# Moving the SBUF-only operations of a gated network to GpSimd and its output sums to VectorE

### What does this kernel compute?

```python
w_gu = dequant_fp4(gate_up_packed, gate_up_scales, 128)    # [2816, 512]
w_down = dequant_fp4(down_packed, down_scales, 128)        # [512, 1408]
gate_up = einsum("bsh,oh->bso", layernorm(x), w_gu)
gate, up = gate_up[..., :1408], gate_up[..., 1408:]
h = silu(gate) * up
y = einsum("bsi,hi->bsh", h, w_down)
x = x + y / sqrt(mean(y * y, axis=-1) + 1e-6)
```

### What was edited?

The product h (`multiply_h`) and its low part (`low_h`) are computed by GpSimd instead of VectorE. All four output products of a tile are scaled and summed by VectorE from PSUM; `down_part` and its two steps on ScalarE and GpSimd go. The output products run three tiles behind and stand one by one behind pairs of gate and up products, and `h_high` and `h_low` have three buffers. A tile's four gate products come before its four up products, and ScalarE makes silu behind the third pair. The points at which the ends of a batch are worked in move by one tile.

```diff
@@ -46,14 +46,14 @@
 XT_GROUPS = (22, 22, 23, 23, 25, 25, 26, 26)
 
 TILES_F = BATCH * FI
-LAG_F = 2
+LAG_F = 3
 Y_PAIRS = ST // 2
 
 
-SQUARE_AT = ((3, 0), (3, 1), (3, 3), (3, 5), (3, 7), (4, 1), (4, 3), (4, 5))
-EPS_AT = ((3, 4), (4, 0), (4, 2), (4, 7))
-RMS_AT = ((3, 5), (4, 1), (4, 4), (5, 0))
-FINISH_AT = ((4, 1), (4, 5), (5, 1), (5, 3), (5, 5), (6, 1), (6, 3), (6, 5))
+SQUARE_AT = ((4, 0), (4, 1), (4, 3), (4, 5), (4, 7), (5, 1), (5, 3), (5, 5))
+EPS_AT = ((4, 4), (5, 0), (5, 2), (5, 7))
+RMS_AT = ((4, 5), (5, 1), (5, 4), (6, 0))
+FINISH_AT = ((5, 1), (5, 5), (6, 1), (6, 3), (6, 5), (7, 1), (7, 3), (7, 5))
 
 
 class Ring:
@@ -1113,13 +1113,18 @@
 
     uses = []
     for n in range(TILES_F + LAG_F):
-        if n < TILES_F:
-            uses += [("gate_up", n, m) for m in range(2 * GROUPS)]
-        if n >= LAG_F:
-            done = n - LAG_F
-            if done % FI == 0 and done:
-                uses += [("y", done // FI - 1, q) for q in range(Y_PAIRS)]
-            uses += [("down", done, j) for j in range(KT)]
+        down = n - LAG_F
+        rows = [("y", down // FI - 1, q) for q in range(Y_PAIRS)] if down % FI == 0 and down else []
+        for m in range(0, 2 * GROUPS, 2):
+            if n < TILES_F:
+                uses += [("gate_up", n, m), ("gate_up", n, m + 1)]
+            if rows:
+                uses += rows[:2]
+                rows = rows[2:]
+                if rows:
+                    continue
+            if down >= 0:
+                uses += [("down", down, j) for j in ((0, 1) if down % FI == 0 and down and m == 2 else (m // 2,))]
     return uses + [("y", BATCH - 1, q) for q in range(Y_PAIRS)]
 
 
@@ -1130,11 +1135,10 @@
     uses = ffn_uses()
     ring = Ring(uses, SLOTS)
     X_SLOTS = 6
-    DOWN_SLOTS = 3
     out_tiles = out.rearrange("b (t p) f -> (b t) p f", p=P)
 
-    WHICH = (0, 0, 1, 1, 0, 0, 1, 1)
-    GROUP = (0, 1, 0, 1, 2, 3, 2, 3)
+    WHICH = (0, 0, 0, 0, 1, 1, 1, 1)
+    GROUP = (0, 1, 2, 3, 0, 1, 2, 3)
 
     ctx = ExitStack()
     with ctx:
@@ -1148,9 +1152,8 @@
         gate_b = sb("gate_b", [P, 2, SEQ])
         up_a = sb("up_a", [P, 2, SEQ])
         up_b = sb("up_b", [P, 2, SEQ])
-        h_high = sb("h_high", [P, 2, SEQ], f32r)
-        h_low = sb("h_low", [P, 2, SEQ], f32r)
-        down_part = sb("down_part", [P, DOWN_SLOTS, SEQ])
+        h_high = sb("h_high", [P, 3, SEQ], f32r)
+        h_low = sb("h_low", [P, 3, SEQ], f32r)
         yT = sb("yT", [P, KT, SEQ])
         y = sb("y", [P, ST, F])
         residual = sb("residual2", [P, 4, F])
@@ -1185,14 +1187,6 @@
         def wait_emptied(eng, use):
             eng.wait_ge(emptied[ring.bank[use]], ring.turn[use] + 1)
 
-        def added(n, j):
-
-
-            return (n // FI * (FI - 1) + n % FI - 1) * 2 + j // 2 + 1
-
-        def on_gpsimd(j):
-            return j % 2 == 1
-
         def x_slot(n, k):
             return (n // FI * KT + k) % X_SLOTS
 
@@ -1200,9 +1194,7 @@
             return consts_of["gu"](GROUP[m], n % FI + FI * WHICH[m])
 
         def part_of(n, m):
-            if WHICH[m]:
-                return up_a[:, n % 2] if m < 4 else up_b[:, n % 2]
-            return (gate_a if m < 4 else gate_b)[:, n % 2]
+            return ((gate_a, gate_b), (up_a, up_b))[WHICH[m]][GROUP[m] // 2][:, n % 2]
 
         def flat(slot):
             return psum[:, slot].rearrange("p a t -> p (a t)")
@@ -1218,7 +1210,7 @@
                 if use >= X_SLOTS:
 
                     before = use - X_SLOTS
-                    last = ("gate_up", before // KT * FI + FI - 1, (2, 3, 6, 7)[before % KT])
+                    last = ("gate_up", before // KT * FI + FI - 1, KT + before % KT)
                     sp.wait_ge(products_done, done(last))
                 sp.dma_start(x_parts[:, s].bitcast(f32), x_parts_scratch[c][:, :, k, :]).then_inc(x_loaded[s], 16)
 
@@ -1259,27 +1251,36 @@
                 nc.gpsimd.tensor_tensor(inv_rms[:, c % 2, r:r + 2], mean_square[:, c % 2, r:r + 2],
                                         minus_half[:, 0:2], ALU.pow).then_inc(inv_rms_ready, 1)
 
+            def multiply_h(n):
+                pool.wait_ge(silu_ready, n + 1)
+                pool.wait_ge(up_sum_ready, n + 1)
+                nc.gpsimd.tensor_tensor(up_a[:, n % 2], gate_a[:, n % 2], up_a[:, n % 2], ALU.mult
+                                        ).then_inc(h_ready, 1)
+
+            def low_h(n):
+                pool.wait_ge(h_high_ready, n + 1)
+                if n >= 3:
+                    pool.wait_ge(products_done, done(("down", n - 3, KT - 1)))
+                nc.gpsimd.tensor_tensor(h_low[:, n % 3], up_a[:, n % 2], h_high[:, n % 3].bitcast(f32), ALU.subtract
+                                        ).then_inc(h_low_ready, 1)
+
             for use in uses:
                 if use[0] == "gate_up":
                     _, n, m = use
-                    if m == 5:
+                    if m == 3:
                         wait_emptied(pool, use)
                         nc.gpsimd.tensor_tensor(gate_a[:, n % 2], gate_a[:, n % 2], gate_b[:, n % 2], ALU.add
                                                 ).then_inc(gate_sum_ready, 1)
+                    if m == 4 and n:
+                        low_h(n - 1)
                     if m == 7:
                         wait_emptied(pool, use)
                         nc.gpsimd.tensor_tensor(up_a[:, n % 2], up_a[:, n % 2], up_b[:, n % 2], ALU.add
                                                 ).then_inc(up_sum_ready, 1)
+                        multiply_h(n)
                     if n // FI and (n % FI, m) in RMS_AT:
                         inverse_rms(n // FI - 1, 2 * RMS_AT.index((n % FI, m)))
-                if use[0] == "down":
-                    _, n, j = use
-                    if on_gpsimd(j) and n % FI:
-                        wait_emptied(pool, use)
-                        if n % FI > 1:
-                            pool.wait_ge(y_added, added(n - 1, j))
-                        nc.gpsimd.tensor_tensor(yT[:, j, :], yT[:, j, :], down_part[:, added(n, j) % DOWN_SLOTS],
-                                                ALU.add).then_inc(y_added, 1)
+            low_h(TILES_F - 1)
             for q in range(Y_PAIRS):
                 inverse_rms(BATCH - 1, 2 * q)
 
@@ -1291,9 +1292,9 @@
 
             def round_h(n):
                 act.wait_ge(h_ready, n + 1)
-                if n >= 2:
-                    act.wait_ge(products_done, done(("down", n - 2, KT - 1)))
-                nc.scalar.activation(h_high[:, n % 2], up_a[:, n % 2], ACT.Copy).then_inc(h_high_ready, 1)
+                if n >= 3:
+                    act.wait_ge(products_done, done(("down", n - 3, KT - 1)))
+                nc.scalar.activation(h_high[:, n % 3], up_a[:, n % 2], ACT.Copy).then_inc(h_high_ready, 1)
 
             def square_y(c, r):
                 t = c * ST + r
@@ -1318,40 +1319,19 @@
                     _, n, m = use
                     if m % 2 == 0:
 
-                        if m == 0 and n >= 2:
-                            act.wait_ge(h_ready, n - 2 + 1)
-                        if m == 2 and n >= 2:
-                            act.wait_ge(h_low_ready, n - 2 + 1)
-                        if m == 4 and n >= 2:
-                            act.wait_ge(gate_sum_ready, n - 2 + 1)
-                        if m == 6 and n >= 2:
-                            act.wait_ge(up_sum_ready, n - 2 + 1)
+                        if n >= 2:
+                            act.wait_ge((h_ready, gate_sum_ready, h_low_ready, up_sum_ready)[m // 2], n - 2 + 1)
                         act.wait_ge(products_done, done(use))
                         nc.scalar.activation(part_of(n, m), flat(bank), ACT.Copy,
                                              scale=group_scale(n, m)).then_inc(emptied[bank], 1)
-                    if m == 4 and n:
+                    if m == 2 and n:
                         round_h(n - 1)
-                    if m == 7 and n < LAG_F:
+                    if m == 5:
                         silu(n)
                     if n // FI and (n % FI, m) in SQUARE_AT:
                         square_y(n // FI - 1, SQUARE_AT.index((n % FI, m)))
-                if use[0] == "down":
-                    _, n, j = use
-                    if on_gpsimd(j):
-                        act.wait_ge(products_done, done(use))
-                        if n % FI == 0:
-                            target = yT[:, j, :]
-                        else:
-                            number = added(n, j)
-                            target = down_part[:, number % DOWN_SLOTS]
-                            if number > DOWN_SLOTS:
-                                act.wait_ge(y_added, number - DOWN_SLOTS)
-                        nc.scalar.activation(target, flat(bank), ACT.Copy, scale=consts_of["down"](n % FI, j)
-                                             ).then_inc(emptied[bank], 1)
-                    if j == 1 and n + LAG_F < TILES_F:
-                        silu(n + LAG_F)
```

(54 more changed lines are left out.)

### What does the profiler show before the change?

The page is one execution under the profiler, slowest core; times in us unless marked ns, Lnnn a source line. Parts: engine busy times, 40 slices in busy tenths (PEclk is TensorE's granted clock), DMA queues, the critical chain, the costliest instruction groups (busy, mean ns, idle before and its releaser), DMA issues. The chain is left out here.

```text
span 1902.9 us, 20058 instructions
## 1 busy us (share of the span) xinstructions
PE 1639.5 (86%) x6342; PEld 864.8 (45%) x6342; DVE 1352.6 (71%) x1309; ACT 1062.2 (56%) x1187; POOL 1094.2 (58%) x550
## 2 busy tenths in 40 slices
PE   2999999999999999989999987588888888788774
PEld 2433334333333433333434332266666666666563
DVE  6267775667764667775566785268988898988986
ACT  2256764446663446664456762156666557567564
POOL 0037554556663555654556677037776776776775
PEclk7999999999999999999999988799999999999997
DMA  8201010123010132010022011470001110210201
GB/s 293 73 17 35 28 45 17 45 84 95 29 45 19 34 94 90 28 51 6 21 79 78 8 38 45 137 288 1 33 35 50 62 66 23 89 67 1 71 18 66
DMA packets 85060, 114.39 MB, mean 60 GB/s; under 512 B 12242, under 2 KB 45530, under 8 KB 84954
## 3 DMA queue, kind: packets, MB, share of 16 engines
q1 hardware_dynamic: 84954, 113.07, 17.8%
HBM read 70.59 MB, written 42.33 MB: 59 GB/s over the span
## 5 line engine op out<-in xcount | busy, mean ns | idle before, releaser
L593 POOL TENSOR_TENSOR part_sum<-part_sum,probs 128x1024 f32<-128x1024 f32 x192 | 453.7, 2363 | 243.4 <-ACT probs L702 231.0
L1444 PE MATMUL ffn_psum<-x_parts,w 128*128 128x512 f32 x1408 | 351.2, 403 | 124.0 <-DVE yT L1417 53.0
L698 ACT ACTIVATE probs<-score_psum 128x1024 f32<-128x1024 f32 x256 | 249.5, 1023 | 274.3 <-PE score_psum L1048 272.8
L1444 PEld LDWEIGHTS ffn_psum<-x_parts,w 128*128 128x128 f32 x1408 | 262.4, 191 | 211.7 <-DVE yT L1417 68.7
L827 DVE TENSOR_TENSOR probs<-probs,max_psum 128x1024 f32<-128x1024 f32 x256 | 299.1, 1209 | 61.5 <-PE max_psum L1066 49.0
L816 DVE TENSOR_TENSOR run_max<-score_psum,run_max 128x1024 f32<-128x1024 f32 x192 | 234.6, 1222 | 99.3 <-ACT probs L698 92.1
L1048 PE MATMUL score_psum<-qT,kT 64*128 64x512 f32 x1024 | 269.6, 643 | 31.4 <-DVE run_max L816 27.8
L702 ACT ACTIVATE probs<-probs 128x1024 f32<-128x1024 f32 x256 | 262.1, 1060 | 57.6 <-DVE probs L827 54.2
L1004 PE MATMUL general_psum<-probs,v 128*64 128x512 f32 x1024 | 238.0, 607 | 14.2 <-DVE x_out L860 8.1
L1267 POOL TENSOR_TENSOR gate_a<-gate_a,gate_b 128x1024 f32<-128x1024 f32 x44 | 109.7, 2492 | 207.0 <-DVE gate_b L1396 207.0
L589 POOL TENSOR_TENSOR part_sum<-probs 128x1024 f32<-128x1024 f32 x32 | 75.5, 2359 | 263.9 <-PE general_psum L1013 189.3
(11 more groups left out here) (105 smaller groups left out, 2105.2 us busy)
## 6 DMA issues: line engine op xcount, KB each, us to landing
x_parts_scratch<-x_parts SPq DMA_DIRECT2D x64, 256.0 KB, 2.8
x_parts<-x_parts_scratch SPq DMA_DIRECT2D x16, 1024.0 KB, 7.1
x_in<-in_L_attn_x_dram SPq DMA_DIRECT2D x48, 256.0 KB, 2.7
ffn_values<-stage SPq DMA_DIRECT2D x33, 256.0 KB, 3.4
w<-ffn_values SPq DMA_DIRECT2D x11, 768.0 KB, 19.5
residual<-in_L_attn_x_dram SPq DMA_DIRECT2D x32, 256.0 KB, 3.4
x_scratch<-x_out SPq DMA_DIRECT2D x32, 256.0 KB, 2.6
residual<-x_scratch SPq DMA_DIRECT2D x32, 256.0 KB, 4.0
```

Of the source, the lines that this page charges most:

```text
L593: nc.gpsimd.tensor_tensor(part_sum[:], part_sum[:], probs[:, c % 2, t], ALU.add).then_inc(part_sum_step, 1)
L698: nc.scalar.activation(probs[:, c % 2, t], score_psum[:, g % 2], ACT.Copy).then_inc(raw_done, 1)
L1444: last = nc.tensor.matmul(psum[:, bank, half, :], w[:, i, WHICH[m] * KT + k, :], x_parts[:, x_slot(n, k), part, half * NC:(half + 1) * NC] ...
```

### What were the times without the change?

| | before |
|---|---|
| median of 3 runs | 1902.77 us (1902.51 to 1904.71) |
| the profiled execution, its time | 1904.65 us |
| its span in the profile | 1902.9 us |
| TensorE (PE) busy | 1639.5 us, 86% |
| VectorE (DVE) busy | 1352.6 us, 71% |
| ScalarE (ACT) busy | 1062.2 us, 56% |
| GpSimd (POOL) busy | 1094.2 us, 58% |
| DVE / PE busy from 1690 to 1740 us, in the gated network | 44.24 / 41.46 us of 50 |

### What did the forecast say?

VectorE was taken to bound the gated network before, TensorE after, at 11.2 us a tile: 115 us gained over some 41 tiles, less 20 at batch ends, plus about 5 at the end, giving 1802 us (1784 to 1832, eight in ten).

### Faster or slower?

Faster: a run takes 4.7% less time than it did.

The changed kernel takes 1812.62 us, the median of 4 runs (1812.01 to 1814.34), against 1903.15 us for the kernel before in the same comparison: a ratio of 0.9525, 95% interval 0.9508 to 0.9541. The profiled execution spans 1811.1 us, 91.8 us less than before.

The account below looks back on a forecast made before the run.

Parts of the forecast that it names:

- VectorE bounds the tile, and two emptyings replace 3.15 + 2.20 us: Gated network, VectorE: multiplication and low part leave, two emptyings of 1.28 us come; eight emptyings, about 10 us a tile.
- GpSimd's join of up took 3.32 us: GpSimd, gated network: the join runs against VectorE's low part; counted at 2.4 us once no large SBUF-only operation remains there.
- TensorE then bounds the tile at 10.9 to 11.1 us: Gated network after the change: TensorE's 48 matmuls, at 0.23 us each, set the tile at 10.9 to 11.1 us.
- the ring of engines at 10.8: Three GpSimd operations of 2.4 us, silu at 1.05, one emptying each by ScalarE and VectorE: about 10.8 us a tile.
- 11.2 in all: Gated network: TensorE and the ring disturb each other a little, so a tile takes 11.2 us.
- 2.8 us in some 41 tiles, 115 us: Gated network: each of some 41 tiles gets 2.8 us shorter, 115 us gained in all.
- 20 us against it at the three batch ends: Three batch ends: 20 us lost to VectorE's small operations beside a fuller GpSimd and later loads of x.
- The end gives back 5: End of the kernel: about 5 us gained back against the allowance for the batch ends.
- The strongest other side: GpSimd pays 3.32 us for all four operations: 14.6 us a tile, kernel 1927 us; slower by over 0.2% given 0.04.

### Why was the prediction right, and where it was off?

The prediction was 1802 us, within 1784 to 1832, and faster; the kernel took 1812.62 us against 1903.15.

**The main cause.** In the kernel before, VectorE's two SBUF-only operations of a tile waited for GpSimd. The multiplication took 3.15 us and the subtraction for the low part of h 2.20 us beside GpSimd's output sums and joins; in the same kernel, in the tile behind a batch's end, where GpSimd has no output sums to make and no large operation was running when they began, they took 1.22 and 1.24 us. VectorE's timeline of the kernel before shows the two, GpSimd's the gap of 9.15 us in which the first one ran:

```profile
1593.13 1.22 DVE L1366 TENSOR_TENSOR up_a<-gate_a,up_a 128x1024 f32<-128x1024 f32 x1
...
1599.74 1.24 DVE L1373 TENSOR_TENSOR h_low<-up_a,h_high 128x1024 fp32r<-128x1024 f32 x1
```

```profile
1597.33 2.42 POOL L1267 TENSOR_TENSOR gate_a<-gate_a,gate_b 128x1024 f32<-128x1024 f32 x1 [9.15 <-DVE gate_b L1396]
```

So 1.93 + 0.96 = 2.9 us of a 14.0 us tile were waiting, on the engine that empties PSUM. The change puts both on GpSimd and gives VectorE two emptyings instead. VectorE's count of large operations stays at eight; the waiting goes, and the tile falls by 2.95 us to 11.04. The new split of the work (h and its low part on GpSimd, all output sums on VectorE) gives this without the one-by-one order of the output products: with these in their old block two tiles behind, with two buffers, and with silu behind the last emptying of up, the kernel took 1802.5 us at 11.27 us a tile. It does not give it by itself: with silu before that emptying the same kernel took 1878.3 us at 13.30 us a tile, because ScalarE's queue then made VectorE wait instead, 2.55 us a tile. The new order with the old split (h and its low part on VectorE, half of the output sums on ScalarE and GpSimd) took 2019.3 us with the old operations at their old places, and 1867.9 us in the better of the two arrangements tried. There an ordinary tile came down to 11.44 us, although both SBUF-only operations still took 2.2 us: VectorE's standing of 1.31 us a tile was gone, and the multiplication waited 1 us less. So in ordinary tiles either part of the change wins most of the 2.95 us. Only with the split does the kernel keep that gain, since without it a batch end cost 25 to 30 us, against some 15 in the changed kernel.

**VectorE bounds the tile, and two emptyings replace 3.15 + 2.20 us.** Right in sum: 2.8 us a tile were forecast and 2.95 measured. The prediction did not say why those two operations took so long, and read the removal as work leaving VectorE; it is a wait that left. Its remark that GpSimd's join of up took 3.32 us only because it ran against VectorE's subtraction was right: it now takes 2.41 us.

**TensorE then bounds the tile at 10.9 to 11.1 us, with the ring of engines at 10.8 just behind; 11.2 in all.** The ring is the chain in which each waits for the one before: up is emptied, joined and multiplied, the next gate joined, silu made, and up emptied again. The two were right in size and in the wrong order. The chain of waits of an ordinary tile runs through the ring in 11.04 us (six operations and some 0.3 to 0.4 us of handovers), and with silu moved behind the last emptying of up, which takes it out of the ring, the tile became 10.88 us, of which TensorE's matmuls were all. TensorE's size came from a reading that was a little generous: 6.64 us for 28 matmuls are 0.237 each, which would be 11.4 us for 48, and not 0.23; the 10.88 us measured are 0.227 each.

**2.8 us in some 41 tiles, 115 us.** 39 tiles gave 115.1 us. That the sum is met so closely is luck: each tile gave more than forecast, and fewer of them gave it. The first four tiles together lost 1.7 us, since before they took only 9.4 to 12.2 us, and after the change 10.7 to 12.5.

**20 us against it at the three batch ends.** This is the term that was mis-sized: 28.5 us, which is most of the 10 us that the forecast missed. The reason given, VectorE's small operations beside a fuller GpSimd, held for the larger part: the final operation of a batch took 1.48 us on average after 0.74 before, up to 2.62 where it met GpSimd's subtraction, and the 24 of them 35.6 us after 17.7. Moving three of the eight of a batch away from that subtraction took the kernel to 1800.9 us, 12 us less. The other reason, x loaded later, shows only 0.3 us of TensorE's waiting. A part is neither: the first tile of each end, in which TensorE transposes the sums and none of VectorE's small operations stand, took 4.1 us more than an ordinary tile, after 2.3 before. What makes up the rest was not tested.

**The end gives back 5.** It gave 5.8 us.

**The strongest other side, GpSimd at 3.32 us for all four operations, 1927 us.** It did not come: GpSimd's four operations took 2.4 to 2.5 us, and in an ordinary tile nothing on VectorE reads two operands from SBUF any more. Where such operations stay, half of it does come: with the old split in the new order, in the run that took 1867.9 us, GpSimd took 3.4 us for each of its two joins, 2.4 for each output sum, and had no gap in an ordinary tile.

The Trainium skill, page "SBUF — State Buffer", section "Who interferes with whom", states that a VectorE instruction with two SBUF inputs contends with a GpSimd instruction that reads SBUF, that the port pair which the two engines share is an exclusive lock, with the order of issue deciding who blocks, and that a VectorE instruction with at most one SBUF input outside the two-port modes does not contend. The traces here agree: an emptying, with one operand in PSUM, took 1.27 to 1.29 us beside GpSimd and alone, while the final operation of a batch, with two in SBUF, took from 0.74 to 2.62.

What stays open: no run kept the new split and put the up products back among the gate products, so what that part of the order is worth is not known. Of the 25 to 30 us that a batch end costs with the old split in the new order, the trace shows 5.8 us in which TensorE waits for GpSimd's last output sum, and final operations on VectorE of 2.03 us each; no run took the rest apart. And the tile of 11.27 us with the block of output products is TensorE's by its chain, with 20 matmuls of gate and up in 4.81 us, 0.24 each instead of 0.227. In that stretch the weight loads wait twice a tile for VectorE's output sums, 0.24 and 0.44 us, which would account for it but was not tested.

### What carries over to other kernels?

Read a long VectorE operation against GpSimd's timeline before calling it work: an operation that takes 1.2 us alone and 3.2 us in the profile is mostly a wait, and trading it for a PSUM emptying of equal size can free the whole difference. Where GpSimd has the time (2.4 us here for what takes VectorE 1.2 alone), try the operations that read SBUF only on GpSimd and leave VectorE to PSUM; the few SBUF-only ones that stay on VectorE belong where GpSimd is waiting. Two parts of a change can do the same job, so test each without the other, and check that an engine's in-order queue (here silu before an emptying) does not hide what a part is worth.

### What did the runs show of the hardware?

A small operation can cost as much as the GpSimd operation that it meets: VectorE's addition of a constant to 128x2 elements took 0.16 us or 2.32 us in the kernel before, the latter beside GpSimd's output sums. And a stall can have a price behind it: in the run of the old split in the new order that took 2019 us, TensorE stood 3.33 us, and then twelve matmuls came 0.43 to 0.45 us apart instead of 0.227, at a granted clock of 0.50 instead of 1.00 (1.2 instead of 2.4 GHz). The view of windows of that run (length, busy time of PE, PEld, DVE, ACT and POOL, granted clock, DMA share, GB/s):

```profile
1399.00:1404.50 5.50, 5.50 (x26) 4.56 (x25) 3.76 (x4) 3.30 (x4) 3.48 (x2) 1.00 0.96 343
1404.50:1409.00 4.50, 1.17 (x7) 0.63 (x5) 4.50 (x3) 1.78 (x3) 2.16 (x1) 0.85 0.06 23
1409.00:1414.00 5.00, 5.00 (x12) 3.93 (x13) 2.25 (x2) 3.02 (x3) 3.78 (x2) 0.50 0.00 0
1414.00:1419.00 5.00, 5.00 (x23) 4.07 (x22) 3.71 (x4) 2.75 (x3) 1.82 (x2) 0.95 0.00 0
```

The granted clock is 1.00 before the stall and 0.50 behind it, so part of what this tile takes beyond TensorE's 10.9 us is paid after the wait, not in it. The changed kernel pays it too: in its first batch end TensorE stood 1.86 us, and its next eight matmuls took 3.56 us instead of 1.98.
